# Row-tiled products and paired heads in a four-layer gated cross-attention network

### Which function is being tuned?

```python
# x: (8, 100, 256), ctx: (8, 361, 192); four layers, each x += tanh(g_xattn[l]) * xattn(ln(x), ctx),
# then x += tanh(g_ffn[l]) * ffn(ln(x)).
def bitnet_linear(x, W, b):                    # layer 0; one scale over all of x
    w_scale = max(mean(abs(W)), 1e-5)
    qW = sign(W) * (abs(W) > 0.5 * w_scale)
    i_scale = max(max(abs(x)), 1e-8) / 127
    qx = clip(round(x / i_scale), -128, 127)
    return (qx @ qW.T) * (w_scale * i_scale) + b
def L0_xattn(x, ctx):
    image = bitnet_linear(bitnet_linear(ctx, W_d2v, b_d2v), W_img, b_img)
    fused = bitnet_linear(x, W_txt, b_txt)
    for Wa, ba in ((W_att0, b_att0), (W_att1, b_att1)):
        kv = bitnet_linear(image, Wa, ba); k = concatenate([kv, kv], -1)
        fused = fused + 0.1 * softmax(fused @ k.T / 16) @ k
    h = relu(bitnet_linear(concatenate([fused, mean(image, 1)], -1), W_f1, b_f1))
    return bitnet_linear(h, W_f2, b_f2)
def L1_xattn(x, ctx):                          # 8 heads of 64
    ctx = concatenate([ctx, prompt @ w_prompt, x @ w_img], 1)
    q, k, v = x @ w_q, ctx @ w_k, ctx @ w_v
    return heads(softmax(q @ k.T / 8) @ v) @ w_out + b_out
def L2_xattn(x, ctx):                          # 16 heads of 64, one null key ahead of the 361
    q = layer_norm(x, g_norm) @ Wq
    k, v = split(ctx @ Wkv)
    k, v = concatenate([null_k, k]), concatenate([null_v, v])
    return layer_norm(heads(softmax(masked(q @ k.T / 8)) @ v) @ Wout, g_out)
# L0_ffn, L1_ffn, L2_ffn: eight experts, two of them per token; L3: S4D with FiLM, ternary FFN
```

### What was edited?

In the first stage the product that takes out the rounding constant is made with 128 rows, 127 of them zero, in place of one; filler products with zeros are put around the maxima and behind image units; the normalisation of the text and all of the rounding of `W_f1` and half of that of `W_f2` go to GpSimd (the other half of `W_f2` to GpSimd in the next stage, which also holds back the loads of four of the expert slots); ScalarE takes two of the eight key units. In the attention of layers one and two (the second and third) the weights for the last 64 context features lie on both partition halves, and tiles are made in groups, up to four: first the null product or the 128-row products of all, then the 64-row products, which alternate between the upper and the lower half. The heads of `l2_attn` go in pairs, one on each half.

```diff
+            def wait_for(i):
...
+            def multiply(i, product):
                 bank = c.psum[:, i % BANKS, :]
-                for (lo, hi), rows, lhs, rhs, start, stop in products:
-                    if rhs is None:
-                        ident = c.ident if lhs.dtype == F32 else c.ident_b
-                        dst = bank if lhs.dtype == F32 else bank.bitcast(BF16)
-                        last = pe.transpose(dst[0:rows, lo:hi], lhs, ident[0:lhs.shape[0], 0:lhs.shape[0]])
-                    else:
-                        last = pe.matmul(bank[0:rows, lo:hi], lhs, rhs, start=start, stop=stop)
-                last.then_inc(tile_summed, 1)
+                (lo, hi), rows, lhs, rhs, start, stop = product
+                if rhs is None:
+                    ident = c.ident if lhs.dtype == F32 else c.ident_b
+                    dst = bank if lhs.dtype == F32 else bank.bitcast(BF16)
+                    return pe.transpose(dst[0:rows, lo:hi], lhs, ident[0:lhs.shape[0], 0:lhs.shape[0]])
+                return pe.matmul(bank[0:rows, lo:hi], lhs, rhs, start=start, stop=stop)
+            i = 0
+            while i < len(tiles):
+                together = range(i, i + dict(groups).get(i, 1))
+                for n in together:
+                    wait_for(n)
+                for left in range(max(len(tiles[n][1]) for n in together), 0, -1):
+                    for n in together:
+                        products = tiles[n][1]
+                        if left <= len(products):
+                            last = multiply(n, products[len(products) - left])
+                            if left == 1:
+                                last.then_inc(tile_summed, 1)
+                i = together[-1] + 1
...
-        self.sum_rows = few.take(4, 256, dt=F16, rows=1)
-        self.minus_row = few.take(HT, dt=F16, rows=1)
+        self.sum_rows = few.take(4, 256, dt=F16)
+        self.minus_row = few.take(HT, dt=F16)
...
-        act = [*range(16), 22, 26]
+        act = [*range(16), 21, 22, 24, 26]
...
-        for n in ("att0", "att1", "txt"):
+        for n in ("att0", "att1"):
             self.pool_signs(pool, link, n)
+        pool.wait_ge(self.rooted, 1)
+        for b in range(G):
+            pool.tensor_scalar(c.xn_all[:, b, :], c.x_all[:, b, :], c.ln_mv[:, b, 0:1], c.ln_rstd[:, b:b + 1],
+                               ALU.subtract, ALU.mult).then_inc(self.normed, 1)
+        self.pool_signs(pool, link, "txt")
         pool.wait_ge(self.f1_scaled, 1)
-        self.pool_signs(pool, link, "f1", self.POOL_F1)
-    def pool_signs(self, pool, link, name, end=None):
+        self.pool_signs(pool, link, "f1")
+        pool.wait_ge(self.f2_scaled, 1)
+        self.pool_signs(pool, link, "f2", 0, self.EARLY_F2)
...
+        dve.memset(self.sum_rows, 0.0).then_inc(self.cleared, 1)
...
+            if u == 3:
+                dve.wait_ge(self.std, 1)
+                dve.reciprocal(c.ln_rstd[:, :], c.ln_rstd[:, :]).then_inc(self.rooted, 1)
...
-        def normalize(b):
-            dve.tensor_scalar(c.xn_all[:, b, :], c.x_all[:, b, :], c.ln_mv[:, b, 0:1], c.ln_rstd[:, b:b + 1],
-                              ALU.subtract, ALU.mult).then_inc(self.normed, 1)
-        normalize(0)
-        self.take_rows(dve, 3)
-        normalize(1)
...
-            prod, back, at = self.prod[f"att{n}"], self.back[:, 2:3], COL_AT[f"L0_xattn_b_att{n}"]
-            link(dve.tensor_tensor(prod, self.wsc[f"att{n}"], self.step["img"], ALU.mult))
-            link(dve.reciprocal(back, prod))
-            dve.tensor_scalar(self.shift[:, 2, n:n + 1], c.cols[:, at:at + 1], back, None, ALU.mult)\
-               .then_inc(self.shifted, 1)
-            dve.wait_ge(self.shifted, 3 + n)
-            dve.tensor_scalar(prod, prod, 1.0 / 16.0, None, ALU.mult).then_inc(self.scaled, 1)
-        for b in range(2, G):
-            normalize(b)
-        dve.wait_ge(self.scaled, 2)
+            at = COL_AT[f"L0_xattn_b_att{n}"]
+            dve.scalar_tensor_tensor(self.prod[f"att{n}"], self.wsc[f"att{n}"], 1.0 / 16.0, self.step["img"], ALU.mult,
+                                     ALU.mult).then_inc(self.scaled, 1)
+            dve.tensor_scalar(self.shift[:, 2, n:n + 1], c.cols[:, at:at + 1], 1.0 / 16.0, None, ALU.mult)\
+               .then_inc(self.scaled, 1)
+        dve.wait_ge(self.normed, G)
+        dve.tensor_reduce(self.x_top[0:S, 0:1], c.xn_all, AX.XY, ALU.max, apply_absolute_value=True)\
+           .then_inc(self.x_peaked, 1)
+        dve.wait_ge(self.scaled, 4)
...
-            dve.tensor_scalar(self.pair_of(self.kv[:, o, :], p), self.unit_banks(g), self.shift[:, 2, o:o + 1],
-                              self.prod[f"att{o}"], ALU.add, ALU.mult).then_inc(self.dve_took, 1)
+            dve.tensor_scalar(self.pair_of(self.kv[:, o, :], p), self.unit_banks(g), self.prod[f"att{o}"],
+                              self.shift[:, 2, o:o + 1], ALU.mult, ALU.add).then_inc(self.dve_took, 1)
...
+        link(dve.tensor_tensor(self.prod["txt"], self.wsc["txt"], self.step["x"], ALU.mult))
         take_kv(20, 4)
-        take_kv(21, 5)
-        self.shifts(dve, link, 3, "txt", self.step["x"])
+        self.take_rows(dve, 3)
+        dve.wait_ge(self.f1_total, 1)
+        self.weight_scale(dve, link, "f1", c.psum[:, 7, 8:9]).then_inc(self.f1_scaled, 1)
         take_kv(23, 6)
-        take_kv(24, 7)
...
+            act.activation(self.pair_of(self.kv[:, 1, :], p), self.unit_banks(g), ACT.Identity,
+                           scale=self.prod["att1"], bias=self.shift[:, 2, 1:2]).then_inc(self.act_took, 1)
+        act.wait_ge(self.scaled, 4)
+        take_kv(21, 2)
...
+        self.sum_weight_rows(pe, [qw.img], FULL)
+        fill(c, pe, 6, 6)
...
+        fill(c, pe, 5, 8)
...
+            fill(c, pe, 6, 1)
...
+        fill(c, pe, 6, 8)
         pe.wait_ge(self.peaked, PAIRS + 3 + 16)
         spread_peak(c, pe, self.amax[:, 0:1], 6, P, self.crossed)
+        fill(c, pe, 5, 8)
...
-        pieces = [("f1", lo) for lo in range(self.POOL_F1, 4096, self.PIECE)]
-        pieces += [("f2", lo) for lo in range(0, 2048, self.PIECE)]
...
-            if 4 <= i < 4 + len(pieces):
-                name, lo = pieces[i - 4]
-                self.dve_signs(dve, link, name, slice(lo, lo + self.PIECE))
...
+            load_slot(c, sp, 1)
+            sp.wait_ge(f2_rounded, 1)
+            for n in range(2, SLOTS):
                 load_slot(c, sp, n)
+        @block.gpsimd
+        def _(pool):
+            front.rounded_w = f2_rounded
+            front.pool_signs(pool, chain(pool, pool_linked), "f2", front.EARLY_F2)
...
+def attention_in_pairs(c, name, a, heads, keys, chunks, w_out, finish, filler):
+    N, R = heads // 2, 2
+    width = chunks[0][1]
+    TURNED, MIXED, OUT = 4, 6, 7
+    TO_TURN, TO_MIX, TO_PROJECT = 2, 3, 5
+    with c.stage(name, "cleared", "scores", "peak", "exp", "inverted", "attn", "turned", "taken", "mixed", "o_taken",
+                 "projected", "added", "filled", "fill_took") as (
+            block, (cleared, scores, peak, exp_ready, inverted, attn, turned, taken, mixed, o_taken, projected, added,
+                    filled, fill_took)):
+        def score_of(i):
+            return c.psum[0:S, i % (2 * R), 0:keys]
+        @block.tensor
+        def _(pe):
+            def score(p):
+                if p >= R:
+                    pe.wait_ge(peak, 2 * (p - R) + 2)
+                for h in range(2):
+                    r = slice(64 * h, 64 * h + 64)
+                    pe.matmul(score_of(2 * p + h), a.q_t[r, p, :], a.k_t[r, p, :], start=True, stop=True)\
+                      .then_inc(scores, 1)
+            def turn(p):
+                pe.wait_ge(attn, 2 * p + 2)
+                if p >= 1:
+                    pe.wait_ge(taken, p)
+                for h in range(2):
+                    for n in range(len(chunks)):
+                        last = pe.transpose(c.psum[0:width, TURNED + h, n * S:(n + 1) * S],
+                                            a.exp[:, (2 * p + h) % (2 * R), n * width:(n + 1) * width],
+                                            c.ident[0:S, 0:S])
+                last.then_inc(turned, 1)
+            def mix(p):
+                pe.wait_ge(taken, p + 1)
+                if p >= 1:
+                    pe.wait_ge(o_taken, p)
+                for h in range(2):
+                    r = slice(64 * h, 64 * h + 64)
+                    for n, (lo, w) in enumerate(chunks):
+                        last = pe.matmul(c.psum[r, MIXED, 0:S], a.v[0:w, n, 2 * p + h, :],
+                                         a.exp_t[0:w, p % 2, h, n, :], start=(n == 0), stop=(n == len(chunks) - 1))
+                last.then_inc(mixed, 1)
+            def project(p):
+                pe.wait_ge(o_taken, p + 1)
+                return pe.matmul(c.psum[0:S, OUT, 0:D], a.o_t[:, p, :], w_out[:, p, :], start=(p == 0),
+                                 stop=(p == N - 1))
+            for p in range(N + TO_PROJECT):
```

(144 more changed lines are left out.)

78 lines of the change are left out of this document (29 added, 49 removed).

### What did one profiled run look like?

How to read it: one execution, slowest core, us unless ns; L and a number is a source line. 1 busy time by engine, 2 the same in 40 slices (tenths; PEclk the granted TensorE clock), 3 DMA queues, 4 the chain that set the end, 5 groups by cost and what they waited for, 6 DMA issues and landing times. The chain is left out here.

```text
span 535.5 us, 6669 instructions; the slowest of 8 cores (494.1 to 535.5 us)
## 1 busy us (share of the span) xinstructions
PE 437.0 (82%) x2050; PEld 274.1 (51%) x2050; DVE 320.0 (60%) x1276; ACT 211.7 (40%) x507; POOL 47.0 (9%) x44
## 2 busy tenths in 40 slices
PE   7969599788787988998997998999999676347632
PEld 3222235666376877355786996322545473233611
DVE  6676854997875998724425875590065543843143
ACT  1445636554479392336314111311265333311522
POOL 1345002940000000000000000000000000400000
PEclk9655556998989999988557999555599957557666
DMA  8972021001994656600000399900000000000000
GB/s 246 296 238 119 0 89 69 2 0 64 334 331 163 237 230 231 241 0 1 0 1 1 121 350 335 428 22 0 0 0 1 2 0 0 2 1 0 0 2 8
DMA packets 6614, 55.76 MB, mean 104 GB/s; under 512 B 1090, under 2 KB 2354, under 8 KB 3250
## 3 DMA queue, kind: packets, MB, share of 16 engines
q1 hardware_dynamic: 6578, 55.33, 29.6%
HBM read 55.22 MB, written 0.10 MB: 103 GB/s over the span
## 5 line engine op out<-in xcount | busy, mean ns | idle before, releaser
L1395 PEld LDWEIGHTS psum<-xn_t,slots 128*128 128x128 f32 x544 | 70.7, 208 | 1.8
L1395 PE MATMUL psum<-xn_t,slots 128*128 128x100 f32 x544 | 70.6, 291 | 0.0
L1411 PE MATMUL psum<-slots,work 128*100 128x256 f32 x208 | 51.1, 389 | 5.5 <-DVE x L1480 2.0
L2047 DVE SCALAR_TENSOR_TENSOR work<-work 128x128 f32<-128x128 f32 x200 | 43.3, 286 | 0.1
L1411 PEld LDWEIGHTS psum<-slots,work 128*100 128x100 f32 x208 | 33.1, 170 | 16.1 <-issue 4.5
L1744 ACT ACTIVATE work<-psum 128x100 f32<-128x100 f32 (+5 forms) x41 | 17.2, 420 | 58.2 <-PE psum L196 57.8
L256 ACT ACT_TABLE_LOAD x19 | 24.4, 1283 | 24.2 <-PEq L93 23.2
L1690 DVE CUSTOM_DVE_ANT_0 work<-psum,xn_all_t 100x362 f32<-100x362 f32 x16 | 8.4, 533 | 38.0 <-PE psum L1606 38.0
L196 PE MATMUL psum<-ctx,slots 128*128 128x361 f32 (+1 forms) x36 | 24.5, 808 | 3.7 <-PEq L93 3.7
L1606 PE MATMUL psum<-work 64*100 64x362 f32 (+2 forms) x64 | 23.5, 533 | 2.1 <-PEq L93 1.2
L913 PE MATMUL psum<-work 128*128 128x361 f16 x64 | 22.2, 499 | 3.2 <-ACT work L794 3.2
(11 more groups left out here) (417 smaller groups left out, 864.0 us busy)
## 6 DMA issues: line engine op xcount, KB each, us to landing
slots<-in_f_experts SPq DMA_DIRECT2D x8, 2048.0 KB, 13.5
slots<-in_f_experts SPq DMA_DIRECT2D x8, 1536.0 KB, 8.5
slots<-in_l SPq DMA_DIRECT2D x2, 2048.0 KB, 12.6
slots<-in_f SPq DMA_DIRECT2D x2, 2048.0 KB, 12.5
slots<-in_l SPq DMA_DIRECT2D x1, 4074.0 KB, 19.9
ctx_all_t<-in_l SPq DMA_DIRECT2D x1, 2496.0 KB, 18.1
ctx_all_t<-in_ctx_pairs SPq DMA_DIRECT2D x4, 541.5 KB, 7.5
slots<-in_w SPq DMA_DIRECT2D x1, 2048.0 KB, 22.4
```

The source lines that it names most:

```text
L1395: last = pe.matmul(c.psum[:, bank, j * S:(j + 1) * S], w[:, k, (f0 + j) * P:(f0 + j + 1) * P], c.xn_t[:, k, :], start=(k == 0), stop=(k == ...
L1411: last = pe.matmul(c.psum[0:S, 6 + e % 2, 0:D], h[:, u % RING_H, j, :], w_down[:, f0 + j, :], start=(f0 + j == 0), stop=(f0 + j == FT - 1))
L2047: dve.scalar_tensor_tensor(self.junk[:, l % 2, :], V[:, j, :], 1.0, U[:, n, :], ALU.mult, ALU.mult, accum_out=c.ker[:, k, l:l + 1]).then_i ...
```

### How fast was the old version?

| | value |
|---|---|
| time, median of 3 | 534.08 us (533.55 to 535.52) |
| the profiled execution | 537.24 us, span of its slowest core (core 5) 535.5 us |
| spans of the eight cores | 501.1, 494.1, 530.4, 496.4, 496.2, 535.5, 531.8, 494.6 us |
| mean granted clock of TensorE on them | 0.821, 0.842, 0.769, 0.836, 0.836, 0.762, 0.770, 0.839 |
| busy, core 5 | PE 437.0 (82%), VectorE 320.0 (60%), ScalarE 211.7 (40%), GpSimd 47.0 (9%) |

### Faster or slower?

The kernel now needs 11.0% less time.

The changed kernel takes 477.34 us (median of 4 runs, 474.86 to 479.22) against 533.82 us: ratio 0.890, 95% interval 0.878 to 0.902. The profiled execution took 474.86 us; its slowest core spans 473.1 us. The time is that of the slowest core, and in each execution TensorE's clock falls on some cores and not on others (two more executions of the changed kernel took 474.93 and 497.84 us, the second with two cores at a mean clock of 0.763 and 0.740), so the cores are compared one by one.

A forecast was written before the change was run, and what follows sets the result against it. The prediction took TensorE at 1.2 GHz to bound the first stage's products and layer two's attention products. Savings of 17 (first stage) + 10 (layer two's products) + 3 (layer one) + 6 (head pairs) = 36 us gave 498 us, range 474 to 519.

The forecast's parts named there:

- First stage: Up to the end of the rounds: key units 6 us, image units and first ones 4, row scaling 2, rounds 5; together 17.
- Ahead of the rounds: First stage before its rounds: key units save 6 us, image units and the first ones 4 us, row scaling 2 us.
- filler products close the gaps: First stage: fillers, with full-row products, were to give TensorE 2.4 GHz for much of 21 to 80 us.
- Rounds: First stage's rounds, VectorE busy 11.86 of 12 us: seven weight pieces of 0.90 us go to GpSimd, half counted, 5 us.
- its way to the other side: Row halves don't overlap, low clock stays, GpSimd ends the first stage some 12 us later: 540 us; slower 0.06.
- Products of layer one: Layer one's attention: 64-row halves of four tiles run side by side on both partition halves, saving 3 us.
- Products of layer two: Layer two's attention: four fewer products of about 1.4 us in sequence give 6 us, the values 4 us, together 10.
- The likeliest case: Whole kernel: savings sum to 36 us, giving 498 us, without the low clock vanishing on all cores in later layers.
- The alternative of 475 us: Later layers: if the low clock vanishes there on all cores too, the kernel takes 475 us.
- Heads in pairs: Layer two's attention: paired scores and mixes side by side; ScalarE and VectorE bound at some 3 us against 3.8, saving 6 us.

### Why was the prediction right in direction and range, and 21 us too high?

The predicted time was 498 us (474 to 519); 477.3 us was measured. The kernel is 56.5 us faster, and the main cause is TensorE's granted clock: in the first stage's products (54 to 80 us) it was 0.50 and is 0.87, and in layer two's products on the slowest core it was 0.53 and is 0.96. Of the 62.4 us that the slowest core gained between the two traces, 38.4 us are in two stretches: layer two's products, 54.6 to 28.4 us, and the first stage's, 48.6 to 36.4 us.

- **First stage, forecast 17 us: measured 21.0 on the core that ended last (core 5), 16.9 on one whose clock stayed full in the later attention stages (core 4).** Ahead of the rounds 12 us were forecast and 18.1 and 15.0 came. The mechanism was right: the product that takes out the rounding constant had one live row, and with 128 rows (127 of zeros) in the kernel before, and nothing else changed, the image and key products took 39.2 to 40.8 us on all cores in place of 48.6, and the kernel 523.4 us in place of 538.5; the rest of the change in this stage brought another 2 to 4 us there. With one row put back into the changed kernel five of eight cores fell back to 44 to 45 us, three stayed at 37.1. The step "filler products close the gaps" is not seen to carry anything: without them the kernel took 475.5 us, ratio to before 0.882 against 0.890, and their intervals overlap.
- **Rounds, forecast 5 us of those: measured 2.9 and 1.9.** GpSimd, which got the weight rounding from VectorE, now ends the stage. Timeline of core 5 after:

```profile
106.26 1.15 POOL L596 TENSOR_TENSOR work<-q_signs,work 128x512 f16<-128x512 f16 x1
...
107.86 0.17 DVE L1175 TENSOR_REDUCE q_top<-l_avg 128x1 f32<-128x16 f32 x1 [4.61 <-PEq L93]
107.86 0.21 PE L1240 MATMUL psum<-zeros 128*128 128x64 f16 x1 [5.41 <-PEq L93]
```

  GpSimd's last piece is over at 107.41 us; TensorE had waited 5.41 us and VectorE 4.61 us. The prediction had named this as its way to the other side, with GpSimd ending 12 us later than VectorE would; what is seen is a wait of 5 us, inside a stage that is shorter all the same.
- **Products of layer one, forecast 3 us: measured 5.7** (24.3 to 18.6 us at full clock, 7.3 on the core that ended last). The step priced only the overlap of 64-row products. With the groups kept and all 64-row products on one half, the stage took 21.1 us; with the groups off, 24.0. So 2.9 us come from fewer changes between 128-row and 64-row products and 2.5 us from the overlap. At full clock four key tiles of layer two take 6.4 us alternating, 5.25 us grouped and 4.04 us side by side: a product costs 0.80 us when each follows one of the other shape and 5.25 / 8 = 0.66 us when four of a shape follow each other. The Trainium skill, *TensorEngine Tiling (Array Packing)*, "Key Properties", says that changing the tiling mode drains TensorE; the trace agrees, with 0.80 against 0.66 us a product.
- **Products of layer two, forecast 10 us: this is the step that failed.** The likeliest case let the clock stay at 0.50 and took off four products of each kind. Measured are 26.2 us on the core that ended last, of which 23.5 (54.6 to 31.1) are the clock alone, and 3.5 us on a core where the clock had been full anyway. With the groups off and all else as changed, four of eight cores fell to 0.50 there again (54.5 us for the stage) and the kernel took 508.6 us; with the groups on and no overlap possible, no core fell and it took 481.3 us. So it is the grouping by shape, not the side-by-side running, that held the clock. A shorter time ahead of the stage does not do it: with the first stage's full-row products alone two of eight cores fell. The cores that fell were those that had taken 46.4 to 46.7 us for the experts just before (the others 47.2 to 48.0), and in the changed kernel all eight took that time and none fell.
- **The alternative of 475 us**, if the low clock in the later layers vanished on all cores, came close by number and not by content: it vanished in layer two's products and stayed in layer one's attention, where in the trace two cores still take 41.8 and 43.4 us against 30, and these two end last (473.1 us against 459 to 465). The groups and pairs do not touch that attention.
- **Heads in pairs, forecast 6 us: measured 8.0 and 7.8** as a difference of the two traces. But with one head at a time put back into the changed kernel it took 511.7 us, 34 us more. The faster products now end before VectorE's rounding of the last layer's weights; TensorE idles 5.6 us, its clock falls to 0.50, and with the pairs it is back at 1.00 within 8 us. With single heads it stayed at 0.50 for most of the stage on six of eight cores, for 71 to 74 us of attention; the other two took 46.3 us. So parts that add up to 35 us on a core with a full clock (16.9 + 5.7 + 3.5 + 7.8, and 1.5 in the rest) do not add up on the slowest core: each also decides whether the next stage gets its clock.
- **Also given away:** the products of layer two end about 5 us ahead of VectorE, so of their own gain on a full-clock core only 3.5 us are seen.

What stays open: why only some cores lose the clock for the same instructions, what tips layer one's attention, and in which stage two cores lost it in the execution of 497.84 us, which has no trace. No run changed the attention of layer one, and none made groups in one layer only.

### What carries over to other kernels?

Read the granted clock by stage and by core before pricing a change: the time is that of the core with the lowest clock, and a stretch at 0.50 with TensorE all but fully busy is worth more than any waiting time around it. Fill the rows of the array (zeros will do) and put products of one shape behind each other before trying to overlap them; in layer two's key tiles the order alone gave half of the saving at full clock, and it kept the clock up in the stage. After each speed-up look at who ends the stage: work moved to GpSimd and a weight rounding on VectorE both became the last to finish, and the idle time behind the second cost a version with single heads the clock of the next stage.

### What did the runs show of the hardware?

- TensorE can stay at its lower level, 1.2 GHz, though it is busy all the time. With single heads it was busy for 35.00 of 35 us (345 to 380 us) at 0.50; with alternating 128-row and 64-row products for 53.08 of 54 us at 0.53. With pairs of heads the clock was 0.95 (335 to 360 us), with groups of one shape 0.96 (304 to 333 us). The Trainium skill, *TensorE: Matmul & The Clock Gate*, "What's actually happening", says that the throttled state is the default and activity releases the throttle; in those two stretches TensorE was active and the throttle stayed, and the measurement decides.
- Rows of zeros can raise the clock: 127 of them in the product that takes out the rounding constant, with nothing else changed, raised the clock of 54 to 80 us from 0.50 on all eight cores to 0.70 to 0.82, with TensorE busy for less time (core 2: 21.90 before, 20.64 us with them).
- A 64-row product of 361 columns in f32 takes as long as a 128-row one, 0.66 us, when alone on its half (2.62 us for four of either shape); two on different halves take 0.71 us ((308.63 - 307.21) / 2). The Trainium skill, *TensorE: Matmul & The Clock Gate*, "Why this matters for your kernels", says that the gain for a small contraction is in the concurrency of tiles and not in a shorter product; the trace agrees, with 0.66 us for one and 0.71 us for two.
- The lower clock in layer two's products was all or nothing: 31.1 or 54.6 us before, nothing between, on each of the eight cores.
- GpSimd takes 1.24 us to normalise a block of 100 x 256 in f32, for which VectorE took 0.41 us.
